# Loads of x and 125-row stores split into transfers of 112 and 13 partitions

### What does this kernel compute?

```
def rgcn(x, W, self_w, b):                     # 8 edge types
    xW  = einsum('ni,rio->rno', x, W)
    msg = xW[edge_type, src]
    return segment_sum(msg, dst) + x @ self_w + b

h   = relu(rgcn(layernorm(x), W1, self_w1, b1))
x   = x + rgcn(h, W2, self_w2, b2)
z   = layernorm(x)
# router: one choice of 2 of 8 experts from mean(z); y: the weighted sum of
# their gelu feed-forward nets (256 -> 512 -> 256)
out = x + layernorm(y + z) * gamma + beta
```

### What was edited?

Each load of a block of x, each store of a block of `lnx`, each store of a tile of `h` and each store of a tile of the output becomes two transfers: one of partitions 0 to 111 and one of partitions 112 to 124. Both raise the same semaphore by 16, so the counts that are waited for double. The loads of tiles from `lnx`, `h` and x inside the layers stay single. The diff, without two places where a count of 48 for `lnx_out` becomes 96 and the count for `h_out` doubles:

```diff
@@ -50,6 +50,7 @@
 TAIL_PARTS = 5 + RSQRT_N
 RSQRT_STEPS = 12
 TN = 125
+PARTS = ((0, 112), (112, 125))
 NT = N // TN
 assert NT * TN == N
 WIN = 12
@@ -341,8 +342,9 @@
 
         def load_x(eng, b):
             t0, t1 = XB[b]
-            eng.dma_start(bulk[0:TN, t0:t1, :],
-                          x[t0 * TN:t1 * TN, :].rearrange("(t p) d -> p t d", p=TN)).then_inc(x_in[b], 16)
+            rows = x[t0 * TN:t1 * TN, :].rearrange("(t p) d -> p t d", p=TN)
+            for a, z in PARTS:
+                eng.dma_start(bulk[a:z, t0:t1, :], rows[a:z]).then_inc(x_in[b], 16)
 
 
         @block.sync
@@ -371,8 +373,9 @@
                 eng.wait_ge(ln_ready, b + 1)
                 if t1 == NT:
                     eng.wait_ge(ln_ready_v, 1)
-                eng.dma_start(lnx[t0 * TN:t1 * TN, :].rearrange("(t p) d -> p t d", p=TN),
-                              bulk[0:TN, t0:t1, :]).then_inc(lnx_out, 16)
+                rows = lnx[t0 * TN:t1 * TN, :].rearrange("(t p) d -> p t d", p=TN)
+                for a, z in PARTS:
+                    eng.dma_start(rows[a:z], bulk[a:z, t0:t1, :]).then_inc(lnx_out, 16)
 
             def load_weights(L):
                 eng.dma_start(W[:, 0:KT * R, :], gW[L].rearrange("r (h p) o -> p (r h) o", p=P)).then_inc(w_in, 16)
@@ -389,15 +392,16 @@
 
             def store_h(t, m):
                 eng.wait_ge(h_ready, t + 2)
-                eng.dma_start(h1[bass.ds(TN * t, m), :], hout[0:m, :]).then_inc(h_out, 16)
+                for a, z in PARTS:
+                    eng.dma_start(h1[bass.ds(TN * t + a, z - a), :], hout[a:z, :]).then_inc(h_out, 16)
 
             eng.dma_start(bet, beta.rearrange("(a d) -> a d", a=1).to_broadcast([P, D])).then_inc(beta_in, 16)
 
             for L in range(2):
                 if L == 0:
-                    eng.wait_ge(lnx_out, 48)
+                    eng.wait_ge(lnx_out, 96)
                 else:
-                    eng.wait_ge(h_out, 16 * NT + 16)
+                    eng.wait_ge(h_out, 32 * NT + 32)
                     eng.wait_ge(lin_done, NT + 1)
                 load_weights(L)
                 load_rows(L, 0, TN)
@@ -433,10 +437,12 @@
             with eng.Fori(0, FGROUPS) as q:
                 for i in range(4):
                     eng.wait_ge(o_ready, 4 * q + i + 1)
-                    eng.dma_start(out[bass.ds(TN * (4 * q + i), TN), :], zrow[i][0:TN, :]).then_inc(o_out[i], 16)
+                    for a, z in PARTS:
+                        eng.dma_start(out[bass.ds(TN * (4 * q + i) + a, z - a), :],
+                                      zrow[i][a:z, :]).then_inc(o_out[i], 16)
 
             for i in range(4):
-                eng.wait_ge(o_out[i], 16 * FGROUPS + 16)
+                eng.wait_ge(o_out[i], 32 * FGROUPS + 32)
 
         def order_check(eng):
 
@@ -582,7 +588,7 @@
 
             def relu_rows(t, m):
                 eng.wait_ge(lin_done, t + 2)
-                eng.wait_ge(h_out, 16 * t + 16)
+                eng.wait_ge(h_out, 32 * t + 32)
                 eng.activation(hout[0:m, :], plin[0:m, 0:D], ACT.Relu).then_inc(h_ready, 1)
 
             def keep_xfT(t, m):
@@ -893,7 +899,7 @@
             for s in (self_turned, selfT_ready, lin_done, h_ready, x1_ready, xfT_ready, xf_turned, *gen_mm, *gen_add, *gen_win, *gen_key):
                 eng.sem_inc(s, 1)
             for s in (h_out, *o_out):
-                eng.sem_inc(s, 16)
+                eng.sem_inc(s, 32)
             eng.sem_inc(gelu_done, SR)
             eng.sem_inc(y_read, 4)
             eng.sem_inc(tail, TAIL_N)
@@ -947,13 +953,13 @@
                 assert not rest
                 eng.scalar_tensor_tensor(out=ln_shift[0:TN, t0:t1], in0=ln_mv[0:TN, t0:t1, 0], scalar=-1.0,
                                          in1=ln_rs[0:TN, t0:t1], op0=ALU.mult, op1=ALU.mult).then_inc(ln_stat, 1)
-            eng.wait_ge(x_in[0], 16)
+            eng.wait_ge(x_in[0], 32)
             for t in range(*XB[0]):
                 ins = stats_of(t)
             step(ins)
             for b in range(2):
 
-                eng.wait_ge(x_in[b + 1], 16)
+                eng.wait_ge(x_in[b + 1], 32)
                 scale(b, meanwhile=[lambda t=t: stats_of(t).then_inc(ln_stats_in, 1) for t in range(*XB[b + 1])])
                 if b == 0:
                     bases()
@@ -1208,7 +1214,7 @@
                     eng.wait_ge(fin, FIN_N * q + n[0])
                 for i in range(4):
                     eng.wait_ge(down_done, 4 * q + i + 1)
-                    eng.wait_ge(o_out[i], 16 * q + 16)
+                    eng.wait_ge(o_out[i], 32 * q + 32)
                     eng.scalar_tensor_tensor(out=in_parts(z(i)), in0=in_parts(ybank[i][0:TN, 0:D]),
                                              scalar=1.0 / WSCALE, in1=xf_view(4 * q + i, TN), op0=ALU.mult,
                                              op1=ALU.add).then_inc(y_read, 1)
```

### Where does the old version spend its time?

The page is one execution under the profiler, slowest core; times in us unless marked ns, Lnnn a source line. Parts: engine busy times, 40 slices in busy tenths (PEclk is TensorE's granted clock), DMA queues, the critical chain, the costliest instruction groups (busy, mean ns, idle before and its releaser), DMA issues.

```text
span 1075.4 us, 20758 instructions
## 1 busy us (share of the span) xinstructions
PE 883.7 (82%) x5041; PEld 709.1 (66%) x5041; DVE 567.5 (53%) x2004; ACT 267.7 (25%) x491; POOL 700.7 (65%) x754
## 2 busy tenths in 40 slices
PE   0049998999998998995898889989888999559994
PEld 0047766777766776874787768777667777326774
DVE  1624444444444444431556566566566665559875
ACT  2301222212212212130123223223223211155530
POOL 0267777777777777754777777777777777335530
PEclk9995999998999999996589999999999999769997
DMA  3263434334434334435344343343443443020011
GB/s 114 77 193 108 117 115 122 116 115 123 115 114 124 114 115 123 115 95 163 106 115 120 114 123 116 115 123 116 114 125 113 117 123 108 11 89 1 20 38 38
DMA packets 58778, 113.49 MB, mean 106 GB/s; under 512 B 11759, under 2 KB 37434, under 8 KB 58746
## 3 DMA queue, kind: packets, MB, share of 16 engines
q0 software_dynamic: 31968, 87.34, 28.2%
q1 hardware_dynamic: 25018, 24.00, 7.1%
q10 hardware_dynamic: 1760, 1.79, 0.5%
HBM read 105.40 MB, written 7.68 MB: 105 GB/s over the span
## 4 chain that ended last, share of the span: by engine, by line
PE 56%; DMA 22%; issue 9%; DVE 8%; POOL 2%; DVEq 2%; SPq 1%; ACT 0%; POOLq 0%; ACTq 0%
PE pchunk L769 25%; PE plin L746 18%; DMA ring<-h,idx_slot 9%; DMA ring<-lnx,idx_slot 8%; PE pchunk L848 4%; DVE agg L1043 3%; PE plin L741 3%; DMA bulk<-in_x 2%; POOL ring L498 2%; DMA lnx<-bulk 1%; PE plin L737 1%; PE pmisc L865 1%; PE ptr L865 1%; PE pxf L865 1%; PE plin L865 1%
## 5 line engine op out<-in xcount | busy, mean ns | idle before, releaser
L769 PEld LDWEIGHTS pchunk<-ring 128*128 128x128 f32 x2664 | 408.7, 208 | 220.3 <-issue 118.8
L769 PE MATMUL pchunk<-ring 128*128 128x96 f32 x2664 | 445.8, 296 | 109.3 <-DMA ring<-lnx,idx_slot 38.4
L1043 DVE TENSOR_TENSOR agg<-agg,pchunk 128x192 f32 x666 | 235.7, 354 | 368.6 <-PE pchunk L769 365.3
L498 POOL DMA_INDIRECT ring<-lnx,idx_slot x333 | 315.3, 947 | 121.3 <-issue 72.3
L498 POOL DMA_INDIRECT ring<-h,idx_slot x333 | 315.2, 946 | 119.0 <-issue 70.8
L746 PE MATMUL plin<-bulk,stage 128*125 128x256 f32 x1280 | 379.7, 398 | 0.0
L1025 DVE TENSOR_SCALAR ring<-pattern,keyT 128x96 f32<-128x96 f32 x666 | 194.9, 293 | 57.4 <-issue 57.4
L746 PEld LDWEIGHTS plin<-bulk,stage 128*125 128x125 f32 x1280 | 209.3, 195 | 9.5
L606 ACT ACTIVATE idx_slot<-idx 128x8 int32 (+1 forms) x84 | 17.2, 207 | 440.9 <-PE pchunk L769 436.7
L542 POOL TENSOR_TENSOR agg<-ring,agg 128x500 f16<-128x500 f32 x40 | 49.2, 1240 | 52.5 <-ACT agg L692 50.0
L580 ACT ACTIVATE stage<-agg 128x1000 f32 (+1 forms) x80 | 78.3, 1030 | 0.0
(11 more groups left out here) (141 smaller groups left out, 473.6 us busy)
## 6 DMA issues: line engine op xcount, KB each, us to landing
ring<-lnx,idx_slot POOLq DMA_INDIRECT x333
ring<-h,idx_slot POOLq DMA_INDIRECT x333
bulk<-in_L_gnn_W SPq DMA_DIRECT2D x2, 2048.0 KB
bulk<-lnx SPq DMA_DIRECT2D x20, 125.0 KB
h<-bulk SPq DMA_DIRECT2D x20, 125.0 KB
bulk<-h SPq DMA_DIRECT2D x20, 125.0 KB
bulk<-in_x SPq DMA_DIRECT2D x20, 125.0 KB
out_rows<-agg SPq DMA_DIRECT2D x20, 125.0 KB
```

The lines of the kernel that those rows point to most:

```text
L498: eng.indirect_dma_start(out=gath[s], out_offset=None, in_=table[L][:, :], in_offset=bass.IndirectOffsetOnAxis(ap=idx_slot[:, j:j + 1], ax ...
L769: ins = eng.matmul(pchunk[j % SR][:, h * SC:(h + 1) * SC], gath[s][:, h * P:(h + 1) * P], onehot[j % SR], start=True, stop=True)
L1043: eng.tensor_tensor(to, to, pchunk[j % SR][:, 0:KT * SC].rearrange("p (h r n) -> p h r n", h=KT, r=R), ALU.add).then_inc(chunk_add, 1)
```

### What were the times without the change?

| | us |
|---|---|
| time, median of 3 runs | 1071.0 (1070.57 to 1071.42) |
| span of the profiled execution | 1075.4 |
| TensorE matmuls, busy | 883.7 (82%) |
| GpSimd, busy | 700.7 (65%) |
| VectorE, busy | 567.5 (53%) |
| ScalarE, busy | 267.7 (25%) |
| chain of waits, by engine | TensorE 56%, transfers 22%, issue 9%, VectorE 8% |

### What was expected?

The prediction took the path changed at the start to be bound by transfers using about five of sixteen DMA engines. It summed 16 + 11 + 1.5 = 28.5 us off 1071.0, predicting 1043 us, range 1037 to 1051 us.

### Faster or slower?

Faster: a run takes 2.7% less time than it did.

| | before | after |
|---|---|---|
| time, median of 4 runs each, us | 1070.78 (1069.35 to 1071.42) | 1041.91 (1041.22 to 1042.43) |
| ratio, 95% interval | | 0.9732 (0.9718 to 0.9746) |
| span of the profiled execution, us | 1075.4 | 1039.7 |
| first gather of layer 1 starts, us | 59.57 | 36.73 |

The change saves 28.9 us, 2.7%. Busy time by window of the kernel after, in the columns of the earlier trace rows: the second line lies in the last stores of `lnx`.

What follows compares the result with a forecast made beforehand.

Steps and rivals of the forecast that it cites:

- reading of the low share: Loads of x at the start: 0.34 busy at 121 GB/s means 125 partitions dealt to about five of sixteen engines.
- way to a slower kernel: 112-row transfers still go to few engines, the queue's rate being low; 13-row ones only add issues: 1075 us; slower 0.03.
- The load of x: First wait at the start: 3.05 MB at 300 GB/s plus some 2 us, ending near 11 instead of 27.1: 16 us saved.
- The stores of the normalized rows: Last lnx store before the gathers: first two through before the third is issued, 15.29 us becomes about 4.5: 11 us saved.
- The floor by the edge indices: Before the first gather: indices, copied at 47.5 us, come 16 us earlier too, so the floor still allows about 11 us.
- the start carried through: Gathers of both layers: issued back to back, 947 ns and about 0.3 us between, so the earlier start carries through.
- The end: Two groups of four output stores on the chain: faster transfers, twice the issues at about 0.5 us: 1 to 2 us saved.
- The stores of h: One store per tile in the layers, off the path except the last: about nothing saved.
- The sum: Whole kernel: 16 + 11 + 1.5 = 28.5 us off 1071.0, about 1043 us.

### Why was the prediction right?

**Main cause.** While x was loaded in transfers of 125 rows, the core's 16 DMA engines were busy for 0.34 of their time, and the kernel stood still behind such transfers at its start. With the cut, its first gather comes 22.8 us earlier, the largest part of the 28.9 us saved. The profile of the kernel before showed an engine share of 0.34 at 121 GB/s while x was loaded, steady at 0.34 to 0.35 in each 2 us from 5 to 19 us; split at 112 it was 1.15 at 266 GB/s. The cut, not the splitting, decides: split at 115 and 10 the share was 0.36 and the time 1068.8 us, split at 113 and 12 the share was 0.07 and the time 1297.0 us (one run), split at 112 and 13 the time is 1041.9 us, against 1070.8 us unsplit (1072.3 and 1071.4 in the runs made beside the other two cuts). So the number of transfers is not what counts. As an estimate, share times 16, the large transfers kept 5.4 engines at work with 125 rows, 5.8 with 115, 1.1 with 113 and all 16 with 112 (shares of 1.15 and 1.01); that fits 5, 5, 1 and 16. 125 and 115 divide evenly by 5, 112 by 16, and 113 is a prime, so these four counts agree with the theory that even division decides. No other count was tried, the small transfers were not read apart, and the profile gives the mean share, not that of each engine. The prediction's reading of the low share, as partitions dealt to about five of sixteen engines, fits these runs, and its way to a slower kernel (a low rate of the queue itself) did not occur. That 112 partitions would go to all engines no row of the kernel before showed; the shares of the changed kernel bear it out.

**The load of x: forecast 16 us, measured 13.3.** This term was mis-sized. The prediction let 3.05 MB run at 300 GB/s, with some 2 us ahead of it (in the first 2 us of the kernel before the engines moved 11 GB/s), and put the end of the wait near 11 us; it came at 13.8. Its own terms add up to 12.2 us (10.2 and 2), so 1.2 us of the miss are a slip in the addition. The rest is the rate: between 4 and 12 us the engines were fully busy (a share of 1.15) but moved 266 GB/s, at which 3.05 MB take an estimated 11.5 us, where the last stores later reached 301. The edge lists share this window; that they cause the difference was not tested. With the loads alone split, the kernel took 1058.1 us against 1072.3 beside it, 1.25% less (0.9% to 1.6%).

**The stores of the normalized rows: forecast 11 us, measured 9.6.** Also a little high: the stretch from the last normalization to the landing of the last store went from 15.3 to 5.7 us, where 4.5 were forecast. The forecast let the first two stores be through before the third is issued. They were not, as the engines' work by window in the changed kernel shows:

```profile
27.00:28.50 1.50, 0.28 (x2) 0.00 (x0) 1.29 (x7) 1.22 (x3) 0.00 (x0) 1.00 0.00 0
28.50:29.80 1.30, 0.29 (x2) 0.28 (x3) 1.30 (x7) 1.28 (x3) 0.00 (x0) 1.00 0.75 217
28.50:35.50 7.00, 1.46 (x6) 0.77 (x6) 3.69 (x16) 1.59 (x5) 0.00 (x0) 1.00 0.84 250
```

The engines stand still until 28.5 us. When the third store is issued, at 29.8 us, they have moved only 0.28 MB (217 GB/s for 1.3 us), and by 35.5 us 1.75 MB (250 GB/s for 7 us). The second block alone has 0.90 MB, the second and third together 1.66. The third store thus shares the engines with most of the second. Also, 0.66 us of the stretch is the issue of the first of two transfers. With these stores alone split, the kernel took 1062.6 us against 1072.3 beside it, 0.8% less (0.5% to 1.0%).

**The floor by the edge indices held.** The gathers also wait for the edge indices, and the forecast was that these would come early enough. They moved with x and were copied by 34.2 us, 2.5 us before the first gather at 36.7. And the start carried through one for one: 333 gathers in each layer run at 0.95 us and about 0.3 us between in both kernels.

**The end: forecast 1 to 2 us, the trace shows 1.9.** From the last matmul to the end it took 25.6 us before and 23.7 after. As foreseen, faster transfers are partly paid back by twice the issues. In the chain of waits of the changed kernel the issue of a group's eight output stores now fills most of the wait:

```profile
1022.43 0.32 SPq L441
1022.93 0.32 SPq L441
1023.50 0.32 SPq L441
1024.01 0.32 SPq L441
1024.58 0.32 SPq L441
1025.09 0.32 SPq L441
1025.66 0.32 SPq L441
1026.17 1.39 DMA out_rows<-agg
```

The eight issues (seven lines, and the one with which the transfer's line starts) come some 0.53 us apart, and only 1.39 us are left to the transfer, 4.64 before. From the first issue to the landing a group takes 5.1 us, where four issues took 6.2: of 3.25 us won by the transfer, 2.2 go to the added issues.

**The stores of h: forecast about nothing, the trace shows 0.7 us.** The last of the 20 is on the path between the layers. Its wait on the chain went from 2.57 to 1.53 us, but an issue of 0.32 us and a gap now stand before it; from the last matmul of layer 1 to the first gather of layer 2, 4.06 us became 3.38.

**The sum.** By the traces, 13.3 + 9.6 + 0.7 + 1.9 = 25.5 us; the timed kernels give 28.9. The start was over-forecast by 4 us, and that the total still came within about 1 us of the forecast of 1043 us is luck: about 3 us came from what the forecast did not name. Some 2 of them may lie in the last tile of layer 2, where 32 matmuls took 8.91 us at a granted clock of 0.78 before and 6.92 us at 1.00 after. Splitting only the stores of `h` and of the output saved 4.8 us (2.8 to 6.9), of which the two waits account for 2.6, and there too the clock was 1.00. But with all four places cut at 113 it was 1.00 as well, so that the clock follows from the 112-row stores is not shown. Whether its difference is an effect of the change or chance stays open. Timed apart, the loads of x, the stores of the normalized rows, and the stores of `h` and the output saved 13.4, 8.4 and 4.8 us, together 26.6; with intervals of 2 to 4 us either way on each, this does not differ clearly from 28.9.

### What carries over to other kernels?

Read the engine share beside the rate: a steady fraction such as 0.34 at 121 GB/s, with no engine but VectorE at work beside it (2.38 of 5 us), pointed here to a transfer that uses few engines, not to a full memory; split at 112, the same load ran at 266 GB/s. Of the three cuts tried, the one at 112 paid (2.7%) even at the cost of a second issue, where the transfer was long and awaited; the one at 115 gave 0.3%, and the one at 113 cost 21% (one run). Where stores are short and issued in a row, count the issues: in a group of output stores they gave back 2.2 of 3.25 us.

### What did the runs show of the hardware that was not expected?

One row more cost a factor of ten: while x was loaded, large parts of 112 rows ran at 266 GB/s, of 113 rows at 26 GB/s.

In these runs, transfers at a low engine share went with long issues on the engine that issues them; why is not shown. ScalarE spent 4.67 us on issuing its two loads of x before the change, and 2.23 us on four after it. With the cut at 115 it spent 17.89 us on four; with the cut at 113 a single issue held it for 53.73 us. The timeline lines, first of the changed kernel, then of the one cut at 115:

```profile
0.73 2.23 ACTq L347 DMA_DIRECT2D bulk<-in_x  x4
```

```profile
0.73 17.89 ACTq L347 DMA_DIRECT2D bulk<-in_x  x4
```

SyncE shows the same: issuing the third block of x and the transfer behind it took 0.27 and 10.97 us before the change, 2.44 (for two) and 0.55 us after it.
